# Attention over a dense graph mask: groups of 512 rows in place of 1024, adjacency blocks of 2048 nodes

**Profiler page.** One profiled execution on the slowest core, in us unless ns is written; L12 is line 12 of the kernel. 1 busy time (PEld: TensorE's weight loads), 2 busy tenths in 40 slices (PEclk: granted clock), 3 DMA queues, 4 the chain that ended last, 5 costly groups with the idle time before them and its releaser, 6 DMA issues.

```text
span 967.5 us, 7185 instructions
## 1 busy us (share of the span) xinstructions
PE 932.8 (96%) x2401; PEld 435.2 (45%) x2401; DVE 846.6 (88%) x968; ACT 506.0 (52%) x239; POOL 52.0 (5%) x73
## 2 busy tenths in 40 slices
PE   8668999999999999999999999999999999999994
PEld 8433444444444444444444444444444444444442
DVE  4857989899988998889988998989988899889993
ACT  2438455547455465626654565455646375644701
POOL 4502000000000000000000000000000000000000
PEclk9789999999999999999999999999999999999998
DMA  9999999999999999999999999999999999999500
GB/s 263 328 238 282 346 347 348 348 278 312 346 314 299 259 353 302 333 295 262 352 331 323 258 314 340 325 289 275 341 316 321 286 285 337 310 299 273 169 1 25
DMA packets 280076, 281.16 MB, mean 291 GB/s; under 512 B 9840, under 2 KB 276208, under 8 KB 280032
## 3 DMA queue, kind: packets, MB, share of 16 engines
q1 hardware_dynamic: 138752, 136.59, 50.5%
q10 hardware_dynamic: 138448, 135.48, 50.3%
q0 software_dynamic: 2832, 8.56, 2.6%
HBM read 276.37 MB, written 4.23 MB: 290 GB/s over the span
## 4 chain that ended last, share of the span: by engine, by line
PE 94%; DVE 1%; ACT 1%; issue 1%; ACTq 1%; DMA 0%; POOLq 0%; POOL 0%; DVEq 0%
PE acc L925 45%; PE acc L932 45%; PE turned L948 1%; ACT mask_sb L424 1%; PE turned L863 1%; PE acc L873 1%; DVE pt L660 1%; DMA a_sb<-in_L_gnn_a_dram 0%; PE turned L873 0%; ACTq L293 0%; DVE mask_t L632 0%; ACTq L276 0%; DVE whv L563 0%; PE acc L893 0%; PE turned L850 0%
## 5 line engine op out<-in xcount | busy, mean ns | idle before, releaser
L660 DVE SCALAR_TENSOR_TENSOR pt<-rho,q,mask_t 128x1024 f32<-128x1024 f32 x512 | 638.5, 1278 | 73.2 <-PE acc L932 72.2
L424 ACT ACTIVATE mask_sb<-adj_sb 128x4096 uint8<-128x4096 int32 x126 | 451.5, 3611 | 365.4 <-DVE mask_t L632 332.7
L925 PE MATMUL acc<-pt,whv 128*128 128x512 f32 x1024 | 526.2, 596 | 13.0 <-DVE pt L660 13.0
L932 PE MATMUL acc<-pt,whv 128*128 128x512 f32 x1024 | 524.9, 595 | 0.0
L925 PEld LDWEIGHTS acc<-pt,whv 128*128 128x128 f32 x1024 | 194.2, 191 | 252.9 <-issue 232.2
L932 PEld LDWEIGHTS acc<-pt,whv 128*128 128x128 f32 x1024 | 195.5, 191 | 246.4 <-issue 246.4
L632 DVE STREAM_TRANSPOSE mask_t<-mask_sb 128x1024 uint32<-128x1024 uint32 x128 | 158.4, 1238 | 16.1 <-ACT mask_sb L424 15.7
L385 POOL DMA_DIRECT2D out_dram<-o_sb x28 | 14.9, 537 | 539.4 <-ACT o_sb L488 539.2
L488 ACT ACTIVATE o_sb<-y,shift,rstd 128x128 f32<-128x128 f32 x62 | 24.8, 480 | 2.4 <-DVE shift L708 2.3
L368 POOL TENSOR_TENSOR whv<-whv,v 128x512 f32<-128x512 f32 x16 | 20.9, 1340 | 36.4 <-DVE whv L613 26.1
L474 ACT COPY ht<-acc 128x512 f32<-128x512 f32 x8 | 4.6, 574 | 34.3 <-PE acc L925 34.0
(11 more groups left out here) (83 smaller groups left out, 114.2 us busy)
## 6 DMA issues: line engine op xcount, KB each, us to landing
adj_sb<-in_adj_dram ACTq DMA_DIRECT2D x252, 512.0 KB, 13.7
adj_sb<-in_adj_dram SPq DMA_DIRECT2D x252, 512.0 KB, 13.5
rho<-rho_dram POOLq DMA_DIRECT2D x7, 512.0 KB, 7.5
out_dram<-o_sb POOLq DMA_DIRECT2D x28, 128.0 KB, 5.6
x_sb<-in_x_dram SPq DMA_DIRECT2D x16, 128.0 KB, 8.4
adj_sb<-in_adj_dram SPq DMA_DIRECT2D x8, 256.0 KB, 10.9
adj_sb<-in_adj_dram ACTq DMA_DIRECT2D x8, 256.0 KB, 10.1
x_sb<-in_x_dram POOLq DMA_DIRECT2D x8, 128.0 KB, 7.3
```

The costliest lines, as they stand in the source:

```text
L424: nc.scalar.activation(words, bits, ACT.Relu, scale=MASK_SCALE).then_inc(mask_ready, 1)
L660: nc.vector.scalar_tensor_tensor(out=pt[:, n % PR, :], in0=rho[:, g % 2, :], scalar=q[:, t:t + 1], in1=mask_bytes[w % MT][:, :, k], op0=AL ...
L925: first = nc.tensor.matmul(acc[g % 2][:, 0, :], whv[:, t, 0:D], pt[:, n % PR, 0:HF], start=t == 0, stop=t == RT - 1)
L932: nc.tensor.matmul(acc[g % 2][:, 1, :], whv[:, t, 0:D], pt[:, n % PR, HF:GR], start=t == 0, stop=t == RT - 1).then_inc(pt_used, 1)
```

**Starting point.**

- three runs: 969.17, 969.91, 970.89 us
- the profiled execution: 969.29 us, span 967.5 us
- TensorE busy: 932.8 us (96%), 94% of the chain that ended last
- VectorE busy: 846.6 us (88%), 968 instructions
- ScalarE busy: 506.0 us (52%)
- granted TensorE clock: 0.985 of full speed
- DMA: 281.16 MB, mean 291 GB/s, up to 353 GB/s in a fortieth of the span
- TensorE idle ahead of aggregation matmuls, waiting for numerators: 13.0 us, three times, the longest 8.4 us

**Computes.**

```python
Wh = x @ W                                   # 8192 x 128
e = leaky_relu(Wh @ a[:128] [:, None] + Wh @ a[128:] [None, :], 0.2)
mask = (adj > 0) | eye(8192)
alpha = softmax(where(mask, e, -9e15), axis=1)
out = layernorm(x + alpha @ Wh)              # eps 1e-5
```

**Modification.** A group has 512 rows, one PSUM bank of sums and one matmul per numerator tile; there are 16 groups and eight numerator buffers of 128x512. A slot holds 512 rows by 2048 neighbours (4 MB, runs of 2 KB), three slots, each packed in two instructions of the size of before, and transposed in 128x512 pieces. The last group's matmuls are split in two halves of 256 columns, with the second halves of the last eight tiles behind the first halves. Ahead of the first group the scores' weight vectors come from two VectorE reductions in place of matmuls, 15 of 16 pieces of x are projected ahead of the first aggregation (13 before), and eight score reductions leave VectorE. The finishing steps of a group are at other tile numbers.

```diff
-    H = 2
+    H = 4
     K = 4
-    G = H * K
-    GR = G * P
+    TB = H * K
+    BR = TB * P
+    GR = K * P
+    LU = 2
+    UNITS = H // LU
-    CQ = GR // Q
+    CQ = BR // Q
-    AR = 4
+    AR = 3
-    PR = 5
+    PR = 8
-    EARLY = 40
-    PRODUCTS = 4
-    HELD = 13
-    LAST = PR
+    EARLY = 48
+    PRODUCTS = NX - ES
+    HELD = 15
+    LAST = 8
+    HALF = GR // 2
...
-            for half in range(H):
-                for s in range(H):
-                    load_adj_half(nc.sync, s, half, range(2))
-            for s in range(H, SLOTS):
+            for k in range(UNITS):
+                for b in range(2):
+                    load_adj_unit(nc.sync, k, b)
+            for s in range(1, SLOTS):
                 if s >= AR:
-                    sp.wait_ge(mask_ready, s - AR + 1)
-                load_adj(nc.sync, s, range(2))
+                    sp.wait_ge(mask_ready, (s - AR + 1) * UNITS)
...
+            for m in range(3, MASKS):
+                mask(m)
+                if m % UNITS == UNITS - 1:
+                    load_next(m // UNITS + AR - 1)
...
+                elif g > 0 and c == 3:
                     take_sums(g - 1)
...
-                aggregate_first(n)
-                aggregate_second(n)
+                nc.tensor.matmul(acc[g % 2][:, :], whv[:, t, 0:D], pt[:, n % PR, :],
+                                 start=t == 0, stop=t == RT - 1).then_inc(pt_used, 1)
...
+            def aggregate_half(n, half):
...
+                columns = slice(half * HALF, (half + 1) * HALF)
...
+                last = nc.tensor.matmul(last_ps[half][:, columns], whv[:, t, 0:D], pt[:, n % PR, columns],
+                                        start=t == 0, stop=t == RT - 1)
...
-                elif n // RT > 0 and n % RT == 10:
+                elif n // RT > 0 and n % RT == 8:
                     turn_sums(n // RT - 1)
```

More of the change, by code:

```diff
@@ L140, in gat_resnorm_kernel @@
[L140 to L144, removed]
+        w_px, w_pxt, w_y, w_o, w_sq = (pt[:, k, P:2 * P] for k in range(5))
+        xt = [ht[:, :], y.rearrange("p k d -> p (k d)"), o_sb.rearrange("p k d -> p (k d)"), rho[:, 1, :]]
@@ L145, in gat_resnorm_kernel @@
+        products = [pt[:, PR - PRODUCTS + k, :].rearrange("p (k d) -> p k d", k=K) for k in range(PRODUCTS)]
+        x_rows_sb = x_sb.rearrange("p (n h) k d -> p n (h k) d", h=H)
+        row_slots = N // (K * Q * CQ)
+        e_row = adj_sb[:, 0:row_slots, :, :].rearrange("p s m c -> p (s m c)")
+        t_row = adj_sb[:, row_slots:2 * row_slots, :, :].rearrange("p s m c -> p (s m c)")
         w_x = whv.rearrange("p t d -> p (t d)")[:, 0:N].rearrange("p (k d) -> p k d", d=D)
-        mask_words = mask_sb.rearrange("p m h (i k) -> p m h i k", k=K)
@@ L147, in gat_resnorm_kernel @@
         mask_bytes = [mask_t[:, k, :].bitcast(u8).rearrange("p (i k) -> p i k", k=K) for k in range(MT)]
         eye_bytes = eye[:, :, :].bitcast(u8).rearrange("p k (i l) -> p k i l", l=K)
-        acc = [ctx.enter_context(nc.psum_tensor(f"acc{p}", [P, 2, HF], fp32)) for p in range(2)]
-        turned = ctx.enter_context(nc.psum_tensor("turned", [P, 4, HF], fp32))
+        acc = [ctx.enter_context(nc.psum_tensor(f"acc{p}", [P, GR], fp32)) for p in range(2)]
+        turned = ctx.enter_context(nc.psum_tensor("turned", [P, 2, GR], fp32))
@@ L153, in gat_resnorm_kernel @@
+        proj = ctx.enter_context(nc.psum_tensor("proj", [P, 4, GR], fp32))
         turned_tiles = turned.rearrange("p b (u c) -> p b u c", u=2)
[L154 to L158, removed]
+        tr = [proj[:, k, :] for k in range(TR)]
+        wh_ps = [t.rearrange("p (w c) -> p w c", w=WB)[:, :, 0:D + 1]
+                 for t in (proj[:, 2, :], proj[:, 3, :], turned[:, 0, :], turned[:, 1, :])]
@@ L159, in gat_resnorm_kernel @@
+        WH = len(wh_ps)
+        wa_ps = acc[0][:, 0:D]
+        tmax_ps = acc[0][:, D:D + P]
+        s_ps = acc[1][:, :]
+        rho_t_ps = tr[0]
         tneg_ps = tr[1][:, 0:P]
-        wh_ps = [t.rearrange("p (w c) -> p w c", w=WB)[:, :, 0:D + 1]
-                 for t in (acc[1][:, 0, :], acc[1][:, 1, :], turned[:, 2, :], turned[:, 3, :])]
-        WH = len(wh_ps)
+        wide_ps = proj[:, 2, :]
+        last_ps = [acc[(NG - 1) % 2], proj[:, 2, :]]
         rho_dram = nc.dram_tensor("rho_dram", (RT, P), fp32, kind="Internal").ap()
-        x_in = [sem(f"x_in{n}") for n in range(NG)]
@@ L166, in gat_resnorm_kernel @@
-        x_pool_in = [sem(f"x_pool_in{n}") for n in range(NG)]
+        x_in = [sem(f"x_in{u}") for u in range(NX // 2)]
+        x_pool_in = [sem(f"x_pool_in{u}") for u in range(NX // 2)]
         w_in = sem("w_in")
@@ L169, in gat_resnorm_kernel @@
         adj_in = [sem(f"adj_in{k}") for k in range(AR)]
-        adj_half_in = [[sem(f"adj_half_in{s}_{h}") for h in range(H)] for s in range(H)]
+        adj_unit_in = [sem(f"adj_unit_in{k}") for k in range(UNITS)]
         zeroed = sem("zeroed")
@@ L266, in tiles_of, with span_of @@
             if p < NG - 1:
-                return range(G)
-            return range((p - NG + 1) * K, (p - NG + 2) * K)
+                return range(K)
+            return range((p - NG + 1) * K // 2, (p - NG + 2) * K // 2)
+        def span_of(p):
+            return slice(tiles_of(p)[0], tiles_of(p)[-1] + 1)
         def group_of(p):
             return min(p, NG - 1)
[L274 to L295, removed]
+        def load_x(queue, u, b, landed):
+            queue.dma_start(x_sb[quadrant(b), 2 * u:2 * u + 2, :, :].rearrange("p h k d -> p h (k d)"),
+                            x_pairs[2 * u // H, 2 * u % H // 2, b]).then_inc(landed, 16)
@@ new lines, in wait_x, with adj_piece, load_adj, load_adj_unit @@
+        def wait_x(engine, t):
+            engine.wait_ge(x_in[t // 2], 16 * (Q - 1))
+            engine.wait_ge(x_pool_in[t // 2], 16)
+        def adj_piece(s, b, first, count):
+            n, h, c = s // NC // H, s // NC % H, s % NC
+            return adj_rows[n, h, :, :, c * BR + b * CQ + first:c * BR + b * CQ + first + count]
+        def load_adj(queue, s, b):
+            queue.dma_start(adj_sb[quadrant(b), s % AR, :, :], adj_piece(s, b, 0, CQ)).then_inc(adj_in[s % AR], 16)
+        def load_adj_unit(queue, k, b):
+            width = LU * P
+            queue.dma_start(adj_sb[quadrant(b), 0, :, k * width:(k + 1) * width], adj_piece(0, b, k * width, width)
+                            ).then_inc(adj_unit_in[k], 16)
@@ L297, in gat_resnorm_kernel, with store_last @@
+        def store_last(queue, p, b, stored):
+            columns = slice((p - NG + 1) * HALF, (p - NG + 2) * HALF)
+            queue.dma_start(out_rows[NB - 1, H - 1, b, :, columns],
+                            o_sb[quadrant(b), :, :].rearrange("p k d -> p (k d)")[:, columns]).then_inc(stored, 16)
         block = ctx.enter_context(nc.Block())
@@ L350, in _ @@
                                     pattern=[[-1, P]], channel_multiplier=1).then_inc(ident_ready, 1)
-            for n in range(NG):
-                load_x(nc.gpsimd, n, range(3, Q), x_pool_in[n])
+            for u in range(NX // 2):
+                load_x(nc.gpsimd, u, 3, x_pool_in[u])
             nc.gpsimd.memset(eye[:, :, :], 0).then_inc(eye_zeroed, 1)
@@ L384, in store @@
                 for b in range(Q):
-                    pool.dma_start(out_rows[:, g, b, :, :],
-                                   o_sb[quadrant(b), :, :].rearrange("p (h k) d -> p h (k d)", h=H)
-                                   ).then_inc(o_out, 16)
+                    pool.dma_start(out_rows[g // H, g % H, b],
+                                   o_sb[quadrant(b), :, :].rearrange("p k d -> p (k d)")).then_inc(o_out, 16)
             spread_rho(1)
-            for g in range(NG):
+            for g in range(NG - 1):
@@ L391, in _ @@
                 if g + 2 < NG:
                     spread_rho(g + 2)
-                if g < NG - 1:
-                    store(g)
-            for h in range(H):
-                pool.wait_ge(o_ready, NG + 2 * h)
-                pool.dma_start(out_rows[:, NG - 1, 2, h, :],
-                               o_sb[quadrant(2), h * K:(h + 1) * K, :].rearrange("p k d -> p (k d)")
-                               ).then_inc(o_out, 16)
+                store(g)
+            for p in range(NG - 1, PARTS):
+                pool.wait_ge(o_ready, NG + 2 * (p - NG + 1))
+                store_last(nc.gpsimd, p, 3, o_out)
@@ L401, in _ @@
         @block.scalar
         def _(act):
+            act.dma_start(a_row.rearrange("p k d -> p (k d)"), a_dram.unsqueeze(0).broadcast_to([P, 2 * D])
+                          ).then_inc(a_in, 16)
             act.dma_start(w_sb[:, :], w_dram).then_inc(w_in, 16)
-            with nc.allow_non_contiguous_dma(reason="a_dst and a_src as columns"):
-                for k in range(2):
-                    act.dma_start(a_sb[:, k:k + 1], a_dram[(1 - k) * D:(2 - k) * D].unsqueeze(1)).then_inc(a_in, 16)
@@ L407, in _, with load_next @@
[L407 to L410 removed]
+            for u in range(NX // 2):
```

(169 more changed lines are left out.)

336 lines of the change are left out of this document (129 added, 207 removed).

**Outcome.** Slower: a run takes 13.4% more time than it did.

| | before | changed |
|---|---|---|
| times, us | 969.17 to 971.08, median 970.4 (4 runs) | 1096.67, 1104.62, 1125.70, 1155.82, median 1115.16 |
| ratio, 95% interval | 1 | 1.134 (1.127 to 1.142) |
| profiled execution, its span | 969.29, 967.5 | 1125.70, 1123.9 |

The kernel became slower by 13% at least; the ratio is that of the two shortest runs, which lie within 1% of each other, and the other two are longer still. The forecast was 953 us.

What follows compares the result with a forecast made beforehand. TensorE was taken to bound the kernel, with VectorE just keeping up. The sum was 970 - 15 - 2 - 2 + 4 = 955 us, less 2 us for shorter projection work: 953 us, range 940 to 974.

Steps and rivals of the forecast that it cites:

- The step that failed: TensorE in the aggregation: it bounds the kernel, its columns unchanged, 54.9 us per group of 64 tiles, 892 us in all.
- the turning of the sums: TensorE, each group: turning its sums brings the group from 54.9 to about 55.7 us.
- the ends: Start and finish of the kernel: 15 us of late-mask waits, 2 us for first numerators and 2 us at the finish vanish.
- 12 MB ahead, not 8: Adjacency loads: three 4 MB slots let the queues run further ahead, helping recover most of 15 us at the start.
- The one way given in which the time could end slower: VectorE: 40 ns more fixed cost on each of 1024 numerators makes it the bound, about 990 us; slower had chance 0.15.
- 3.24 us for four numerators and a transpose of half the width: VectorE, each quad: half the width takes about 3.24 us, from 1.02 to 1.04 ns a column and some 0.12 us fixed.
- a group's divisions and statistics: VectorE, each group: division and statistics of four row tiles add 1.9 us, within 55.4 us per group.
- The allowance of 4 us for waits between the engines: TensorE and VectorE: VectorE nearly full but just keeping up, so 4 us were added for waits between the two.
- 55.7: TensorE, each group: 64 tiles at 54.9 us, about 55.7 us with the turning of its sums.
- TensorE's waits at the start: Start: TensorE stood 8.42 and 3.29 us for late masks, then had a slow tile; most of these 15 us come back.
- earlier first numerators: Start: the first numerators, half as wide, come some 2 us earlier.
- the tail: End of the kernel: with two tiles per half rather than four, it ends 2 us earlier.

**Why the prediction was wrong: the loads were taken for granted.**

- **The main cause.** The changed kernel is bound by its loads of the adjacency matrix, which fell from 307 to 252 GB/s between 300 and 900 us, where TensorE wants 305; ScalarE waited 497 us for them in all, 32 before. Each slot of 4 MB is loaded in two halves of 64 partitions by two queues. SyncE reloads its half as soon as the slot is packed, ScalarE some 10 us later, behind the next slot's masks. The halves then move largely one after the other, and 64 partitions take only about 215 GB/s, while both together take 345 to 375. Issuing ScalarE's half at SyncE's time, with nothing else changed, brought the time from 1115 to 979 us. With the loads issued like that, but dealt out so that both queues write the same half at a time, the kernel took 1307 us, at 214 GB/s.
- **The step that failed** is the first, that TensorE bounds the kernel and its columns and the turning of the sums set 892 us: the forecast has no term for the loads. The prediction named them only for the ends, where three slots of 4 MB were to run 12 MB ahead, not 8, and from that it expected nothing but waits to vanish. It read the three slots as a larger store (loaded data that waits to be used), and took their rate of before for granted, though the change touched their runs, slots and order. But the rate hung on two queues working on different halves at the same time, and one queue's head start is not the store: ScalarE's loads of a slot are issued only after the next slot has come in, so this queue had at most two slots of three under way. With slots of twice the size, one fewer, its delay behind SyncE grew from 3.3 to 10.3 us in the median. The trace of before showed the warning: beside stretches at 345 GB/s it had others, from 300 to 305 us for instance, where one queue had 66% and the other 45% of the engines and the rate stayed under 240 for about 1.2 us.
- **The range's upper side was the wrong one.** The one way given in which the time could end slower was put down to a larger fixed cost of VectorE's instructions, 990 us. VectorE did what was forecast: 3.24 us for four numerators and a transpose of half the width, and 2.0 us for a group's divisions and statistics, where 1.9 was forecast. The estimate, from the step of a 128-column and of a 1024-column instruction, was right; that it fits to the digit is partly luck, since the two steps taken strictly give 3.29 us.
- **The allowance of 4 us for waits between the engines was too small.** Once the loads were mended, TensorE still waited 16.4 us in all for the copied sums of the last group, 14 times about 1.2 us, since ScalarE did the copy behind one mask instruction too many. With that moved too, the kernel took 958.8 us, and a group 55.8 us, where 55.7 had been forecast.
- **The ends gave less than forecast**, which took off all of 15 us for TensorE's waits at the start and 2 us each for earlier first numerators and for the tail. With both orders of work changed (ScalarE's half of the loads and its copy of the sums, each moved ahead in its program), the first matmul of the aggregation started at 37.97 us, not 38.44, so 0.5 us were won where 2 were expected. TensorE's waits in the first 55 us still came to 8.0 us (1.70, 1.25 and 5.04), against 13.0 us before: about 5 us won, and some of the slow matmuls behind the waits, of the 15 expected. The tail, from the last sums to the end, took 14.2 us (944.3 to 958.5), against 13.5 before; the 2 us expected of it did not come, as ScalarE copied the second half (946.05) only after it had finished the first half's rows. All in all 11 of the 17 us forecast came, and only with those two orders changed, which the prediction had not questioned.
- **What stays open:** why the two queues take turns once they are out of step, rather than share the engines evenly. Even with both halves issued in the same instant one queue ran ahead at times. Nor do the runs say why, while one queue leads with three quarters, the quarter for the other half adds nothing: the sum was 215 GB/s from 712 to 718 us, with the packets of both slow, so the limit of a half alone does not explain it. Holding SyncE's half back to about ScalarE's time gave 1070 us, with the two issues up to 4.4 us apart. How much of the 136 us that the early issue brought is due to being in step, and how much to the longer head start, these runs do not divide.

**What to carry to other kernels.**

A store in front of an engine is only as deep as its slowest feeder's head start: for each queue, read from the timeline when a buffer is free and when its reload is issued, before counting bytes. When loads are split by partitions between two queues, as here, the rate held only while both halves moved at the same time, so issue them at the same place, and read the rate (GB/s by queue), not the busy share, which was full at 214 and at 373 GB/s alike. When half-size work leaves an engine no spare time, look at the order of the small steps behind it: 1.2 us per group were worth 16 to 20 us in all.

**What the runs showed of the hardware.**

Runs of 2 KB were faster than runs of 1 KB when both halves moved together: 373 GB/s (518 to 525 us of the run in which ScalarE issued its half at SyncE's time), and up to 385 in shorter stretches, against 345 GB/s before (100 to 200 us). A run's packet took about 91 ns at 2 KB and 52 ns at 1 KB, and 165 ns at 2 KB while both queues wrote the same half. So the longer runs did bring something, which the kernel, once the loads kept up and TensorE was the bound, could not use.

Dealing the same loads to the same two queues by other quadrants, with no other change, moved the kernel before from 970 us to between 998 and 1227 us in four runs.

From 300 to 900 us the granted TensorE clock was 0.93 in the changed kernel, a mean of both its levels, where TensorE was busy for 515 of the 600 us. It was 1.00, the upper level throughout, in the same stretch before, where TensorE was busy all the time, and with ScalarE's half issued at SyncE's time, where it was busy for 588 us.
